# Wide attention's steps and PSUM ring reordered, the token mix moved into its weights, and one bias pass of 512 columns per sorted block

### What does this kernel compute?

```python
# layer 2, attention: 16 heads of 64
q, k, v = heads(LN(x) @ w_q), heads(ctx @ w_k), heads(ctx @ w_v)
out = softmax(q k^T * 64 ** -0.5) v @ w_out + b_out
# layer 2, feed-forward: token mix
x_prev = jnp.concatenate([jnp.zeros((B, 1, C)), x[:, :-1, :]], axis=1)
xr = mu_r * x + (1.0 - mu_r) * x_prev
xk = mu_k * x + (1.0 - mu_k) * x_prev
r = jax.nn.sigmoid(jnp.einsum('btc,dc->btd', xr, W_r))
k_act = jnp.square(jax.nn.relu(jnp.einsum('btc,dc->btd', xk, W_k)))
out = r * jnp.einsum('btc,dc->btd', k_act, W_v)
# layer 3, feed-forward: each token goes to its best expert of 8
h = gelu(x @ W1[e] + b1[e])        # 128 -> 512
out = gate * (h @ W2[e] + b2[e])   # 512 -> 128
```

### What does the change do?

In wide attention the two value projections of a batch are both made in the even step, the transposed scores come before the key projection, and ScalarE's and VectorE's orders and the ring of banks (now 18 users over two steps) follow. In the token mix the factors `mu` and `1 - mu` are multiplied into the two weights by GpSimd during the layer norm; TensorE then adds a product with the unshifted and one with the shifted input in PSUM, and the loop over groups is written out. In a sorted block the four bias products of 128 columns become one of 512 columns ahead of the others.

```diff
 wide_attention
-        USERS = (("s0", "s1", "k", "mt", "q", "v", "p0", "p1", "ot"), ("s0", "s1", "k", "q", "v", "p0", "p1", "ot", "yt"))
+        USERS = ("s0", "s1", "k", "mt", "q", "v", "w", "p0", "p1", "ot"), ("s0", "s1", "k", "q", "p0", "p1", "ot", "yt")
+        ORDER = [(i, user) for i in range(2) for user in USERS[i]]
         def turn_of(user, p):
             t = p + LAG[user]
-            return 9 * t + USERS[t % 2].index(user)
+            return 18 * (t // 2) + ORDER.index((t % 2, user))
 tensor
             for t in STEPS_OF:
                 if ok(t):
                     scores(t)
+                if ok(t - ST):
+                    scoresT(t - ST)
                 if ok(t + AHEAD):
                     project("k", t + AHEAD)
                 if t % 2 == 0 and ok(t - MAX_T):
                     turn_max((t - MAX_T) // 2)
-                if ok(t - ST):
-                    scoresT(t - ST)
                 if ok(t + AHEAD):
                     project("q", t + AHEAD)
-                if ok(t):
+                if t % 2 == 0 and ok(t):
                     project_values(t)
+                    project_values(t + 1)
 scalar
             for t in STEPS_OF:
-                if ok(t + AHEAD):
-                    high("k", t + AHEAD)
-                if t % 2 == 0 and ok(t - MAX_T):
-                    store_max((t - MAX_T) // 2)
                 if ok(t - ST):
                     exps(2 * (t - ST))
                 if ok(t + AHEAD):
+                    high("k", t + AHEAD)
                     high("q", t + AHEAD)
-                if ok(t):
+                if t % 2 == 0 and ok(t - MAX_T):
+                    store_max((t - MAX_T) // 2)
+                if t % 2 == 0 and ok(t):
                     high_values(t)
                 if ok(t - ST):
                     exps(2 * (t - ST) + 1)
+                if t % 2 == 0 and ok(t):
+                    high_values(t + 1)
 vector
-                if ok(t):
+                if t % 2 == 0 and ok(t):
                     low_values(t)
+                    low_values(t + 1)
 sorted_experts, up
+                pe.matmul(PS[i % 2][:].rearrange("p (c t) -> p c t", c=4), tab["b1T"][0:96, :],
+                          bias_rows[0:96, bass.ds(4 * expert[i], 4)].unsqueeze(2).to_broadcast([96, 4, 128]),
+                          start=True, stop=False, skip_group_check=True)
                 for c in range(4):
                     dst = PS[i % 2][:, 128 * c:128 * c + 128]
-                    for k, (a, x) in enumerate(((0, 0), (0, 1), (1, 0))):
-                        pe.matmul(dst, halves["up"][:, a, bass.ds(F * expert[i] + 128 * c, 128)], xT16[:, i % 3, x, :],
-                                  start=(k == 0), stop=False)
-                    last = pe.matmul(dst, tab["b1T"][0:96, :], bias_rows[0:96, bass.ds(4 * expert[i] + c, 1)].to_broadcast([96, 128]),
-                                     start=False, stop=True)
+                    for a, x in ((0, 0), (0, 1), (1, 0)):
+                        last = pe.matmul(dst, halves["up"][:, a, bass.ds(F * expert[i] + 128 * c, 128)], xT16[:, i % 3, x, :],
+                                         start=False, stop=(a == 1), skip_group_check=True)
 mixed_weights (new, merged ahead of the layer norm before the token mix)
+        def gpsimd(pool):
+            pool.wait_ge(ffn_loaded[2], 16 * len(loads))
+            pool.tensor_scalar(rest, mu, -1.0, 1.0, ALU.mult, ALU.add).then_inc(mix_step, 1)
+            pool.wait_ge(mix_step, 1)
+            for i, name in enumerate(("wr", "wk")):
+                pool.tensor_scalar(w["mixed"][:, i, 0, :], w[name], mu[:, i:i + 1], None, ALU.mult)
+                last = pool.tensor_scalar(w["mixed"][:, i, 1, :], w[name], rest[:, i:i + 1], None, ALU.mult)
+            last.then_inc(mix_step, 1)
 token_mix, tensor
+            def mixed_product(i, ps, g):
+                x = xnT[:, 512 * g:512 * g + 512]
+                pe.matmul(ps[:], w["mixed"][:, i, 0, :], x, start=True, stop=False, skip_group_check=True)
+                by_batch = ps[:].rearrange("p (b t) -> p b t", b=4)
+                return pe.matmul(by_batch[:, :, 1:128], w["mixed"][:, i, 1, :], x.rearrange("p (b t) -> p b t", b=4)[:, :, 0:127],
+                                 start=False, stop=True, skip_group_check=True)
             def step(g, p):
                 if ok(g):
-                    pe.wait_ge(mixed_done, g + 1)
+                    wait(pe, relu_done, g - 1)
                     wait(pe, r_done, g - 1)
-                    wait(pe, relu_done, g - 1)
-                    pe.matmul(PS[p][:], w["wr"], mixed[:, p, 0, :], start=True, stop=True)
-                    pe.matmul(PS[2 + p][:], w["wk"], mixed[:, p, 1, :], start=True, stop=True).then_inc(rk_ready, 1)
+                    mixed_product(1, PS[2 + p], g)
+                    mixed_product(0, PS[p], g).then_inc(rk_ready, 1)
 token_mix, scalar: relu and sigmoid of group g in step g, where they were in step g + 1
-                    for i in range(2):
-                        last = act.activation(faded[:, p, i, :], x, ACT.Copy, scale=rest[:, i:i + 1])
 token_mix, vector: the square of group g in step g, the gated output of group g - 1 after it
-                        dve.tensor_scalar(m[:, :, 0:1], xs[:, :, 0:1], mu[:, i:i + 1], None, ALU.mult)
-                        last = dve.scalar_tensor_tensor(m[:, :, 1:128], xs[:, :, 1:128], mu[:, i:i + 1], f[:, :, 0:127], ALU.mult, ALU.add)
```

More of the change, by code:

```diff
@@ L472, in ok @@
             return 0 <= p < NPAIR
-        USERS = (("s0", "s1", "k", "mt", "q", "v", "p0", "p1", "ot"), ("s0", "s1", "k", "q", "v", "p0", "p1", "ot", "yt"))
-        LAG = {"s0": 0, "s1": 0, "k": -AHEAD, "q": -AHEAD, "v": 0, "p0": PV, "p1": PV, "ot": TURN, "mt": MAX_T, "yt": OUT}
+        USERS = ("s0", "s1", "k", "mt", "q", "v", "w", "p0", "p1", "ot"), ("s0", "s1", "k", "q", "p0", "p1", "ot", "yt")
+        LAG = {"s0": 0, "s1": 0, "k": -AHEAD, "q": -AHEAD, "v": 0, "w": -1, "p0": PV, "p1": PV, "ot": TURN, "mt": MAX_T, "yt": OUT}
+        ORDER = [(i, user) for i in range(2) for user in USERS[i]]
         RING = (0, 1, 4, 5, 6, 7)
@@ L489, in bank_before @@
             while n >= -9 * AHEAD:
-                t, i = divmod(n, 9)
-                one = USERS[t % 2][i]
-                q = t - LAG[one]
+                odd, one = ORDER[n % 18]
+                q = 2 * (n // 18) + odd - LAG[one]
                 if ok(q):
                     return {"s0": ("max_done", 2 * q + 1), "s1": ("max_done", 2 * q + 2), "k": ("lo_kq", 2 * q + 1),
-                            "q": ("lo_kq", 2 * q + 2), "v": ("lo_v", q + 1), "p0": ("o_done", 2 * q + 1), "p1": ("o_done", 2 * q + 2),
+                            "q": ("lo_kq", 2 * q + 2), "v": ("lo_v", q + 1), "w": ("lo_v", q + 1), "p0": ("o_done", 2 * q + 1), "p1": ("o_done", 2 * q + 2),
                             "ot": ("ot_stored", q + 1), "mt": ("mt_stored", q // 2 + 1), "yt": ("x_done", q // 2 + 1)}[one]
@@ L529, in project_values @@
             def project_values(p):
-                ps = free("v", p)
+                ps = free("vw"[p % 2], p)
                 b, i = divmod(p, 2)
@@ L654, in high_values @@
                 wait(act, s["pv_done"], 2 * (p - 7))
-                src = bank("v", p)[:].rearrange("p (h d) -> p h d", d=dh)
+                src = bank("vw"[p % 2], p)[:].rearrange("p (h d) -> p h d", d=dh)
                 act.activation(V[b % 4][:, 0, 8 * i:8 * i + 8, 0:dh], src, ACT.Copy, scale=1.0 / W_SCALE).then_inc(s["hi_v"], 1)
@@ L1319, in ffn_weights @@
             w["mu"] = W_ffn.take([4], F32)
+            w["mixed"] = W_ffn.take([2, 2, D], F32)
             loads = [(w[n], A[f"F2_{n}"]) for n in ("wr", "wk", "wv")] + [(w["mu"][:, 0:2], A["F2_mu"])]
@@ L2062, in sorted_experts, with mixed_weights @@
         return dict(tensor=tensor, scalar=scalar, vector=vector, gpsimd=gpsimd)
+    mix_step = sem("mix_step")
+    def mixed_weights():
+        w, loads = ffn_weights(2)
+        mu, rest = w["mu"][:, 0:2], w["mu"][:, 2:4]
+        def gpsimd(pool):
[6 more added lines that the diff above has]
+            last.then_inc(mix_step, 1)
+        return dict(gpsimd=gpsimd)
     def token_mix():
@@ L2068, in token_mix @@
         work.restart()
-        faded = work.take([2, 2, 512], F32)
-        mixed = work.take([2, 2, 512], F32)
         r_gate = work.take([2, 512], F32)
@@ L2074, in token_mix @@
         y32 = work.take([2, 512], F32)
[L2075 to L2078, removed]
+        rk_ready, r_done, relu_done, sq_done, v_ready, y_done, yb_ready, x_done = (
+            phase_sem("experts", k) for k in ("rk_ready", "r_done", "relu_done", "sq_done", "v_ready", "y_done", "yb_ready", "x_done"))
         def ok(g):
-            return not isinstance(g, int) or 0 <= g < NG4
+            return 0 <= g < NG4
         def rounds(eng, step):
[L2084 to L2090, removed]
+            for g in range(NG4 + 3):
                 step(g, g % 2)
         def tensor(pe):
```

(39 more changed lines are left out.)

### Where does the old version spend its time?

One profiled execution on the slowest core, in us unless ns is written; L12 is line 12 of the kernel. 1 busy time (PEld: TensorE's weight loads), 2 busy tenths in 40 slices (PEclk: granted clock), 3 DMA queues, 4 the chain that ended last, 5 costly groups with the idle time before them and its releaser, 6 DMA issues. The chain is left out here.

```text
span 1828.5 us, 49945 instructions
## 1 busy us (share of the span) xinstructions
PE 1477.2 (81%) x17632; PEld 1032.8 (56%) x17647; DVE 1176.0 (64%) x2748; ACT 1159.1 (63%) x2275; POOL 959.1 (52%) x918
## 2 busy tenths in 40 slices
PE   3689897599985999659869999999866599945886
PEld 2356565355543666435448888888622366634664
DVE  5476765677774778566667777777545577756332
ACT  3367677455554999657667777777553499962332
POOL 3367677144443988625454444444402488964553
PEclk7799997699996999669979999999976799956999
DMA  5312120000003333010000000000002333131110
GB/s 150 82 51 73 50 72 12 6 1 1 1 15 85 86 83 88 2 47 1 1 5 3 3 3 3 3 3 3 2 7 110 94 94 99 36 93 34 42 53 14
DMA packets 75665, 73.57 MB, mean 40 GB/s; under 512 B 10580, under 2 KB 69434, under 8 KB 75204
## 3 DMA queue, kind: packets, MB, share of 16 engines
q1 hardware_dynamic: 72340, 64.50, 12.3%
q0 software_dynamic: 3120, 6.30, 1.2%
HBM read 40.23 MB, written 25.62 MB: 36 GB/s over the span
## 5 line engine op out<-in xcount | busy, mean ns | idle before, releaser
L1199 POOL TENSOR_TENSOR work<-work 128x512 f16<-128x512 f32 x384 | 435.0, 1159 | 151.9 <-ACT work L1037 134.6
L1111 DVE TENSOR_REDUCE work<-bank 128x4 f16<-128x512 f32 x384 | 257.4, 690 | 66.3 <-PE bank L956 64.0
L1036 ACT ACTIVATE work<-bank 128x512 f16<-128x512 f32 x384 | 243.4, 634 | 86.3 <-PE bank L968 80.2
L1037 ACT ACTIVATE work<-bank 128x512 f32<-128x512 f32 x384 | 244.6, 637 | 0.0
L771 POOL TENSOR_TENSOR work<-work 128x512 f16<-128x512 f32 x128 | 147.5, 1158 | 177.3 <-ACT work L638 176.1
L1619 POOL TENSOR_TENSOR work<-work 128x512 f16<-128x512 f32 x112 | 129.7, 1160 | 189.0 <-ACT work L1613 187.9
L1557 PE MATMUL bank<-xnT,stacks 128*128 128x512 f16 x744 | 189.4, 384 | 6.7 <-DVE work L1631 3.9
L956 PE MATMUL bank<-stacks 128*128 128x512 f16 x384 | 149.9, 393 | 31.1 <-DMA stacks<-in_k_rows 21.1
L983 PE MATMUL bank<-stacks,work 128*128 128x9 f16 x1536 | 152.7, 168 | 8.1 <-POOL work L1199 6.3
L968 PE MATMUL bank<-work,stacks 128*128 128x128 f16 x1536 | 151.3, 222 | 1.1 <-ACT work L1037 0.4
L985 PE MATMUL bank<-stacks,work 128*128 128x9 f16 x1536 | 151.6, 168 | 0.0
(11 more groups left out here) (278 smaller groups left out, 3886.3 us busy)
## 6 DMA issues: line engine op xcount, KB each, us to landing
heads<-work SPq DMA_DIRECT2D x144, 128.0 KB, 2.4
stacks<-heads SPq DMA_DIRECT2D x192, 96.0 KB
work<-ctxT SPq DMA_DIRECT2D x24, 256.0 KB, 3.6
X<-in_x SPq DMA_DIRECT2D x4, 512.0 KB, 6.7
stacks<-in_ctx SPq DMA_DIRECT2D x4, 512.0 KB, 6.3
W_ffn<-in_F_up SPq DMA_DIRECT2D x1, 2048.0 KB, 7.3
W_ffn<-in_F_down SPq DMA_DIRECT2D x1, 2048.0 KB, 11.7
rows<-X SPq DMA_DIRECT2D x1, 2048.0 KB, 8.7
```

The lines of the kernel that those rows point to most:

```text
L1036: act.activation(Phi[:, quad, :], ps[:], ACT.Exp, scale=scale)
L1037: act.activation(P32[:, quad, :], ps[:], ACT.Exp, scale=scale).then_inc(s["exp_done"], 1)
L1111: dve.tensor_reduce(dst, PS[quad % 2][:].rearrange("p (h k) -> p h k", h=4), AX, ALU.max).then_inc(s["max_done"], 1)
L1199: pool.tensor_tensor(Plo[:, quad, :], P32[:, quad, :], Phi[:, quad, :], ALU.subtract).then_inc(s["plo_pool"], 1)
```

### How long did it take before?

| | before |
|---|---|
| median of 3 runs | 1831.55 us |
| the profiled execution: its time, its span | 1830.33 us, 1828.5 us |
| mean granted TensorE clock | 0.887 |
| PE busy | 1477.2 us, 81% of the span |
| DVE, ACT, POOL busy | 1176.0, 1159.1, 959.1 us |
| wide attention, 1120 to 1200 us of the span: PE, DVE, ACT busy of 80 us | 79.75, 61.77, 60.78 us, clock 1.00 |
| token mix, 1360 to 1380 us: PE, DVE, ACT busy of 20 us | 12.45, 9.63, 4.60 us, clock 0.72 |
| sorted blocks, 1670 to 1817 us: PE, DVE, ACT busy of 147 us | 124.39, 45.85, 59.53 us, clock 0.97 |

### What was predicted before the run?

The prediction took TensorE to bound wide attention and the token mix, and ScalarE to wait for it in the sorted blocks. It summed 10 + 17 + 11 = 38 us to reach 1794 us, range 1780 to 1812.

### Faster or slower?

Faster: a run takes 2.2% less time than it did.

The changed kernel took 1790.66 us (median; 1789.26 to 1794.03) against 1831.37 us for the kernel before, a ratio of 0.9781 (95% interval 0.9764 to 0.9797): 40.7 us less. The forecast was 1794 us. The profiled execution has a span of 1787.4 us, against 1828.5 us.

What follows compares the result with a forecast made beforehand.

Steps and rivals of the forecast that it cites:

- 10 us from wide attention: Wide attention: the new ring of banks gives PSUM banks back earlier, with the arithmetic unchanged; 10 us saved.
- 17 us from the token mix: Token mix: mixing leaves ScalarE and VectorE, TensorE does more products; eight groups save about 17 us.
- 11 us from the sorted blocks: Sorted blocks: one 512-column bias pass replaces four of 128 columns; 11 us saved over 39 blocks.
- 5 us per group: Token mix: estimated time of a group after the change, bound by TensorE, against 7.5 us before.
- hold the clock better when it doesn't pause: Token mix: TensorE should keep its clock up better without pauses; no size of its own was given.
- the forecast counted 1 us: Token mix: loss from scaling the weights on GpSimd, 1 us, already counted in the 17 us saved.
- 0.28 us per block: Sorted blocks: estimated saving per block from dropping three weight loads, three dynamic addresses and three switches.
- half of the 21.6 us: Wide attention: waits of 14.6 us (queries, keys) and 7.0 us (values) for PSUM banks, half credited as 10 us.
- The strongest way to end slower: Wide attention: VectorE-bound even steps cost 38 us; with a half-clock token mix, near 1860 us; chance of slower 0.04.
- the token mix run at half clock: Token mix, part of the slower case: 9 us per group, costing 12 us; chance of slower overall 0.04.

### Why was the prediction right, and which terms were off?

The forecast added three terms: 10 us from wide attention, 17 us from the token mix, 11 us from the sorted blocks, 38 us in all, by TensorE bounding all three. Measured were 7.9, 18.8 and 13.7 us with one part in the kernel at a time, 40.4 us together, and 40.7 us for the whole change, so the parts hardly act on each other.

**The main cause** is that TensorE's stream, which sets the end in these stages, lost its pauses: nearly half of the gain (18.8 of 40.7 us) comes from the token mix, where mixing the inputs on ScalarE and VectorE stood in a loop with TensorE's products. It cost the stage by its own length and by the half-rate stretches that went with TensorE's waits for it. At full clock VectorE was at work 5.0 us of a group there (addition and statistics 2.0 us, the gated output 0.7, two mixes of 0.8 start to start, the square 0.7) and then waited some 2 us for TensorE's transposes, which stood behind its products. With the mixing in the weights VectorE does 3.0 us per group, waits, and TensorE bounds the stage: five fp32 products of 0.86 us start to start and 0.43 us of transposes make the measured 4.72 us. The forecast's 5 us per group was near that.

**The clock's part of it** was not priced: the forecast only said that TensorE should hold the clock better when it doesn't pause. Before, the granted clock was 0.78 over the stage, a mix of its two levels (2.4 and 1.2 GHz). Groups that ran at half rate were 8.9 and 9.6 us long. TensorE had stood still 2.4 to 4.2 us ahead of the half-rate groups, but two groups that began after waits of 2.7 and 3.2 us ran at full rate. With four unused products per group ahead of the wait, the clock was 0.97 and the stage fell only from 64.4 to 61.1 us (the kernel by 3.6 us). But those products held up the first five groups. In the last four, where they did not, the stage went from 38.2 to 31.9 us with the clock at full, at 6.8 to 7.2 us between groups that the mixing still paced, and to 26.5 us with the mixing gone. So of the 19.5 us by which the stage became shorter, the clock gave about 6 us that the last four groups show, and up to some 10 us if the half-rate stretches of the first four are added (an estimate: 1.8 us between the first two groups, 3.55 us apart where full rate is 1.72, and at most 1.7 us at the fourth, 8.12 us against 6.45). The shorter loop gave the other 10 to 13 us.

No run parts the mixing's move from the rest of the rewritten stage: relu, sigmoid and square one step earlier, and the loop over groups written out. The looped form may hold about 1 us (an estimate: in the last four groups before, VectorE's statistics took 1.00 us where they take 0.87 after, and two gaps of 0.21 and 0.41 us stood behind them). Scaling the weights on GpSimd cost the layer norm ahead 1.4 us (15.2 to 16.6 us), where the forecast counted 1 us.

**Sorted blocks: right cause, size too small.** The forecast credited 0.28 us per block for three weight loads, three addresses and three switches between bias and half products. Measured: 0.34 us per block (3.64 to 3.30 us with the bias pass alone), and the switches are no part of it: with four bias products kept but moved ahead of the others a block took 3.65 us. What costs is each bias product itself, about 0.14 us for the 128 columns (0.42 us of the 1.67 us that the first product of a block takes went with three of them). The 0.6 us that TensorE stands still ahead of that product in each block ("issue") was there before and is there after.

**Wide attention: near in size, by luck.** The forecast credited half of the 21.6 us that TensorE's weight loads waited for PSUM banks, since the new ring gives the banks back earlier. Of these waits only the 7.0 us ahead of the projections went. Of the 14.6 us ahead of the scores, 8.4 us at the start of the stage and 5.1 us in the steady steps stayed. What came instead was larger, and part of it was given back. The start of the stage, up to the first output projection, took 41.5 us where it took 45.3 us. A steady pair of steps took 10.88 us where it took 11.41 us, as long as nothing stalled: 0.53 us, or 14 us over the 27 steady pairs. These are the starts in a pair before, and in one after (L546 are the scores, L515 the projections, L566 the transposed scores, L554 turns the maxima):

```profile
1209.13 0.40 PE L546 MATMUL bank<-stacks 64*128 64x128 f16 x8
1209.46 0.84 PE L515 MATMUL bank<-work,W_ffn 128*128 128x128 f16 x12
1210.14 0.22 PE L554 MATMUL bank<-ident_h,work 128*128 128x128 f16 x1
1210.29 0.34 PE L566 MATMUL bank<-stacks 64*128 64x128 f16 x6
...
1213.91 0.40 PE L546 MATMUL bank<-stacks 64*128 64x128 f16 x8
1214.35 0.84 PE L515 MATMUL bank<-work,W_ffn 128*128 128x128 f16 x12
1215.12 0.34 PE L566 MATMUL bank<-stacks 64*128 64x128 f16 x6
```

```profile
1213.02 0.40 PE L546 MATMUL bank<-stacks 64*128 64x128 f16 x8
1213.25 0.33 PE L566 MATMUL bank<-stacks 64*128 64x128 f16 x6
...
1214.24 0.84 PE L515 MATMUL bank<-work,W_ffn 128*128 128x128 f16 x12
1214.92 0.22 PE L554 MATMUL bank<-ident_h,work 128*128 128x128 f16 x1
1214.98 0.83 PE L515 MATMUL bank<-work,W_ffn 128*128 128x128 f16 x12
```

The scores take 0.23 us from their first start to the next work when the transposed scores follow at once, and 0.33 and 0.44 us when the key projection followed them. Behind the second of these, the key projection's weight loads waited 0.21 us for the low values (L715) to leave its bank; behind the first, the profile names no wait. About 0.1 us more also stood where the turned maxima (0.15 against 0.06 us) and the second key projection (0.77 against 0.68 us) met the transposed scores. All four are places where products of 64 rows (L546, L566) meet products of 128 rows; a pair had eight such places and now has four. They make 0.49 of the 0.53 us. That the meeting of the two shapes is what costs is read from these rows; no run tried it apart. Most of these pauses were hidden in the modelled ends of the matmuls and counted as busy: PE was busy 79.75 of 80 us before (1120 to 1200 us), and 77.97 us after, with more matmuls done. The Trainium skill ("Trainium Kernel Development and Optimization", section "Performance Expectations") calls matmul busy time a bad metric for how close a kernel is to its roofline because matmuls are pipelined; this trace agrees, with a stage that became faster at less busy time.

Then much of this went back. Every fourth step GpSimd rounds the next inputs ahead of a low half of exponentials, and has to wait for ScalarE's rounding first (2.76 us idle, where it was 1.58 us). TensorE, earlier than before, then stood still ahead of the value products, 8.6 us in 15 waits in all (0.3 us in 1 before, by the same releaser), and every second pair took 11.64 us. With GpSimd's two pieces of work exchanged, and nothing but wide attention's change beside it, the kernel took 1814.22 us where it took 1823.01 us, every steady pair took 10.88 us, and that wait was 0.6 us. So the change left 8.8 us more in that stage.

The strongest way to end slower, an even step bound by VectorE with its two value halves, did not come: VectorE was busy 62.6 of 80 us, and with wide attention's change alone the value halves ended 2.4 us of TensorE's idle time ahead of scores and projections in the whole stage. Nor did the token mix run at half clock: its products run at the full rate from the second half of the first group on, and the stage's granted clock was 0.96.

### What carries over to other kernels?

Where an operand's elementwise mixing stands in a loop with the products, put it into the weights even if the products double, as long as the bounding engine then runs without pauses: here TensorE did twice the gate and key products and the stage fell from 64.4 to 44.9 us. When a reorder makes the bounding engine earlier, look again at the in-order queues of the engines that seemed idle: GpSimd, busy 37 of 80 us, gave back half of wide attention's gain by the order of two pieces of work. When unused work is put into an engine's pauses to measure something, measure where that work sets no pace itself: here the whole stage showed 3.3 us for the clock and its last four groups alone 6.3 us. Judge a pipelined TensorE by start to start of its groups, not by its busy share, and count a stall once where its multiplying and its weight loads both list it.

### What was not expected of the hardware?

A bias product of 128 columns whose address comes from a register cost about 0.14 us, and the first product of a block takes as long with the four ahead of the others as between them (1.66 and 1.67 us), while one product of 512 columns, the same columns streamed, takes 0.23 us from its start to the next product's (1709.98 to 1710.21). Each of the four had a register instruction of its own in the queue of the weight loads (46 ns, 156 of them before against 39 of 60 ns after):

```profile
L1855 PEldq FUSED_REGOPS  x156: 46/46/60, 1671.7 to 1813.3; - x156
```

```profile
L1854 PEldq FUSED_REGOPS  x39: 60/60/60, 1643.7 to 1771.1; - x39
```

How much of the 0.14 us is that instruction and how much the weight load was not tried. Wide attention's twelve products of 128 columns with fixed addresses pass in 0.68 us (1214.24 to 1214.92), the twelve of a sorted block in 1.04 us; this points the same way.
